# Down projection of the 16 4-bit steps in whole fp32 products, with a split ring of slices

**Profile.** How to read it: one execution, slowest core, us unless ns; L and a number is a source line. 1 busy time by engine, 2 the same in 40 slices (tenths; PEclk the granted TensorE clock), 3 DMA queues, 4 the chain that set the end, 5 groups by cost and what they waited for, 6 DMA issues and landing times. The chain is left out here.

```text
span 362.6 us, 4901 instructions; the slowest of 8 cores (357.6 to 362.6 us)
## 1 busy us (share of the span) xinstructions
PE 312.4 (86%) x1846; PEld 220.5 (61%) x1846; DVE 253.8 (70%) x327; ACT 194.1 (54%) x345; POOL 149.1 (41%) x130
## 2 busy tenths in 40 slices
PE   0696978689999999799998857998799977999996
PEld 0464757455645655455354526887677766888885
DVE  5897536789786876962456987799769999932113
ACT  1459372155577775677957623554279912363321
POOL 5334210012432503624122772669344756675430
PEclk9999999999999999989999985999899998999999
DMA  6700000140001001001300202225122120002001
GB/s 185 228 0 1 2 0 2 49 98 2 2 2 38 23 0 61 0 1 61 105 14 1 60 0 68 51 58 116 47 71 54 49 72 0 2 0 58 2 1 58
DMA packets 9967, 14.87 MB, mean 41 GB/s; under 512 B 2356, under 2 KB 5176, under 8 KB 9944
## 3 DMA queue, kind: packets, MB, share of 16 engines
q1 hardware_dynamic: 9944, 14.57, 15.1%
HBM read 13.97 MB, written 0.52 MB: 40 GB/s over the span
## 5 line engine op out<-in xcount | busy, mean ns | idle before, releaser
L676 DVE TENSOR_REDUCE kept_mx<-t_ps 128x2 f32<-128x1024 f32 x64 | 62.6, 1019 | 19.4 <-PE t_ps L661 18.3
L1056 ACT ACTIVATE t_pr<-t_ps 128x512 f32<-128x512 f32 (+3 forms) x128 | 49.5, 439 | 42.3 <-PE t_ps L1128 40.6
L1128 PE MATMUL t_ps<-kept_qs,kept_ks 128*128 128x512 f32 (+3 forms) x192 | 61.1, 386 | 5.0 <-ACT t_pr L1056 2.1
L1021 POOL TENSOR_SCALAR_AFFINE_SELECT t_pr<-t_pr 128x512 f32<-128x512 f32 x32 | 21.5, 672 | 95.7 <-ACT t_pr L1056 95.7
L661 PE MATMUL t_ps<-kept_ks,kept_qs 128*128 128x512 f32 (+3 forms) x160 | 46.3, 371 | 5.6 <-DVE kept_mx L676 5.6
L1128 PEld LDWEIGHTS t_ps<-kept_qs,kept_ks 128*128 128x128 f32 x192 | 34.0, 189 | 27.1 <-ACT t_pr L1056 15.8
L1323 POOL TENSOR_TENSOR b_fl<-b_gg,b_fh 128x512 fp32r<-128x512 f32 x23 | 34.2, 1488 | 31.8 <-ACT b_fh L1376 31.8
L1053 ACT ACTIVATE t_pr<-t_ps,kept_prefix 128x512 f32<-128x512 f32 x64 | 39.3, 689 | 13.1 <-PE t_ps L1128 12.7
L1112 PE MATMUL t_ps<-t_pr,kept_vv 128*32 128x512 f32 (+3 forms) x384 | 41.3, 502 | 1.8 <-POOL t_pr L1021 1.5
L1555 DVE TENSOR_TENSOR b_gg<-b_ps,b_gg 128x512 f32<-128x512 f32 x24 | 16.3, 678 | 36.6 <-ACT b_gg L1369 36.6
L661 PEld LDWEIGHTS t_ps<-kept_ks,kept_qs 128*128 128x128 f32 x160 | 26.9, 190 | 23.7 <-DVE kept_mx L676 18.9
(11 more groups left out here) (231 smaller groups left out, 736.1 us busy)
## 6 DMA issues: line engine op xcount, KB each, us to landing
early_stage<-in_w_swiglu SPq DMA_DIRECT2D x4, 512.0 KB, 4.0
early_stage<-in_gu_codes SPq DMA_DIRECT2D x8, 256.0 KB, 2.6
early_stage<-in_gu_scales SPq DMA_DIRECT2D x64, 32.0 KB, 2.0
a_xb<-in_x SPq DMA_DIRECT2D x2, 512.0 KB, 8.7
early_stage<-in_dn_codes SPq DMA_DIRECT2D x4, 256.0 KB, 2.6
early_stage<-in_dn_scales SPq DMA_DIRECT2D x32, 32.0 KB, 2.1
b_raw_out<-in_w_out SPq DMA_DIRECT2D x2, 512.0 KB, 3.9
a_raw<-in_w SPq DMA_DIRECT2D x1, 960.0 KB, 9.0
```

The costliest lines, as they stand in the source:

```text
L676: return nc.vector.tensor_reduce(dst, scores, AX_X, ALU.max)
L1021: nc.gpsimd.affine_select(out=d, in_=d, compare_op=ALU.is_ge, fill=0.0, base=0, pattern=[[0, G], [1, P]], channel_multiplier=-1)\
L1056: nc.scalar.activation(pr[:, k % P_SLOTS, i, off:CW], ps[:, score_bank(G * k + i), off:CW], ACT.Exp, scale=float(D) ** -0.5).then_inc(exp_ ...
L1128: nc.tensor.matmul(ps[:, score_bank(u), off:CW], ks[:, i % 2, g, kt * P:kt * P + P], qs[:, 2 * g + i // 2, c * CW + off:c * CW + CW], star ...
```

**Starting point.**

| | before |
|---|---|
| median of 3 runs | 364.79 us (362.91 to 365.47) |
| the profiled execution: own time, span | 364.36 us, 362.6 us |
| spans of the 8 cores | 357.6 to 362.6 us |
| busy share PE / PEld / DVE / ACT / POOL | 86 / 61 / 70 / 54 / 41 % |
| POOL L1323 (low part of f) | 23 of 128x512, 34.2 us busy, 1488 ns each |
| POOL L840 (low part of a slice), two buffers | 5 of 128x1024, 14.8 us busy, 2962 ns each |
| ACT L1376 (high part of f) | 24 of 128x512, 15.1 us busy, 628 ns each |

**Computes.**

```python
def _L1_ffn_ref(x, gate_W_packed, gate_scales, up_W_packed, up_scales, down_W_packed, down_scales):
    ...                       # MLP_DIM 2048, values from a 16-entry table times a scale per 32
    Wg = dequant_nvfp4(gate_W_packed, gate_scales)
    Wu = dequant_nvfp4(up_W_packed, up_scales)
    Wd = dequant_nvfp4(down_W_packed, down_scales)
    gate = jnp.einsum('th,nh->tn', xt, Wg)
    up = jnp.einsum('th,nh->tn', xt, Wu)
    gelu = jnp.tanh(0.7978845608028654 * (gate + 0.044715 * gate ** 3)) * gate * 0.5 + gate * 0.5
    inter = gelu * up
    out = jnp.einsum('tn,hn->th', inter, Wd)
x = x + _L1_attn_ref(xn, ...) + _L1_ffn_ref(xn, ...)
```

**Patch.** In the 16 4-bit steps the down projection is one fp32 matmul for each block of 128 rows instead of three fp32r ones: it reads gg and a whole dequantized slice. So f and the down slices are no longer split there; ScalarE writes the down slice whole into a ring of 2. The gate and up slices keep their split in a ring of 4. The split f of the 8 SwiGLU steps uses a ring of 2, in memory that the fifth place of the ring of slices had. `ORDER` is the identity. Waits follow the new counts.

```diff
--- before.py
+++ after.py
@@ -750,7 +750,7 @@
 NIBBLES = 2
 QUARTER = CW // P
 SLICES = 3 * MF // QUARTER
-RING = 5
+RING, DOWN_RING = 4, 2
 LOADS = 16 * (1 + P // BLOCK_ROWS)
 DQ = 4
 CODE_BITS = -(0x72 << 24)
@@ -774,9 +774,8 @@
     parts = stage[:, :].rearrange("p (s n) -> p s n", n=CW)
 
 
-    halves = [qs[:, i, :] for i in range(4)] + [ks[:, 0, i, :] for i in range(2)]
+    halves = [qs[:, i, :] for i in range(8)]
     columns = [ks[:, 1, i, :].rearrange("p (k s) -> p k s", k=KE) for i in range(2)]
-    halves += [qs[:, 4 + i, :] for i in range(4)]
     ring = [tuple(h.rearrange("p (e n) -> p e n", e=NIBBLES) for h in halves[2 * i:2 * i + 2]) for i in range(RING)]
     out_weights = [ks[:, i, 2:4, :].rearrange("p a (m e) -> p (a m) e", e=E) for i in range(2)]
     return {"qkvh": sb("qkvh", [P, KE, 3 * E], F32R), "qkvl": sb("qkvl", [P, KE, 3 * E], F32R),
@@ -790,7 +789,7 @@
             "at_done": sem("at_done"), "ah_done": sem("ah_done"), "al_done": sem("al_done"),
             "s1": sb("s1", [P, TT]), "s2": sb("s2", [P, TT]), "stats": sb("stats", [P, TT, 6]), "mv": sb("mv", [P, TT, 2]),
             "codes_in": [sem(f"codes_in{i}") for i in range(2)],
-            "dq": sem("dq"), "slice_hi": sem("slice_hi"), "slice_lo": sem("slice_lo"),
+            "dq": sem("dq"), "slice_hi": sem("slice_hi"), "slice_lo": sem("slice_lo"), "slice_whole": sem("slice_whole"),
             "ln": sem("ln"), "ln_pool": sem("ln_pool"), "rows_scaled": sem("rows_scaled"),
             "turned": sem("turned"), "x_hi_done": sem("x_hi_done"), "x_lo_done": sem("x_lo_done")}
 
@@ -816,7 +815,7 @@
     dve.wait_ge(early["codes_in"][i % 2], (i // 2 + 1) * LOADS)
     if i >= 2:
 
-        dve.wait_ge(early["slice_lo"], i - 1)
+        wait_slice(dve, early, i - 2)
     for e in range(NIBBLES):
         nc.vector.tensor_scalar(bits[:, e, :], early["codes"][:, i % 2, :], 28 - 4 * e, 3, ALU.logical_shift_left,
                                 ALU.arith_shift_right).then_inc(dq, 1)
@@ -829,14 +828,37 @@
                                    ALU.mult, ALU.mult).then_inc(dq, 1)
 
 
+def is_down(i):
+    return i % 3 == 2
+
+
+def split_slot(i):
+
+    return (2 * (i // 3) + i % 3) % RING
+
+
+def wait_slice(engine, early, i):
+
+    if is_down(i):
+        engine.wait_ge(early["slice_whole"], i // 3 + 1)
+    else:
+        engine.wait_ge(early["slice_lo"], i - i // 3 + 1)
+
+
 def hi_of_slice(nc, act, early, i):
     act.wait_ge(early["dq"], (i + 1) * DQ)
-    nc.scalar.activation(early["ring"][i % RING][0], early["bits"][i % 2].bitcast(F32), ACT.Copy).then_inc(early["slice_hi"], 1)
+    if is_down(i):
+        whole = early["down"][:, i // 3 % DOWN_RING]
+        nc.scalar.activation(whole, early["bits"][i % 2].bitcast(F32), ACT.Copy).then_inc(early["slice_whole"], 1)
+    else:
+        nc.scalar.activation(early["ring"][split_slot(i)][0], early["bits"][i % 2].bitcast(F32), ACT.Copy).then_inc(early["slice_hi"], 1)
 
 
 def lo_of_slice(nc, pool, early, i):
-    hi, lo = early["ring"][i % RING]
-    pool.wait_ge(early["slice_hi"], i + 1)
+    if is_down(i):
+        return
+    hi, lo = early["ring"][split_slot(i)]
+    pool.wait_ge(early["slice_hi"], i - i // 3 + 1)
     nc.gpsimd.tensor_tensor(lo, early["bits"][i % 2].bitcast(F32), f32(hi), ALU.subtract).then_inc(early["slice_lo"], 1)
 
 
@@ -1220,7 +1242,7 @@
 
 CUM_EPS = 1e-6
 STEPS = MF + MU
-FRING = 3
+FRING, SPLIT_RING = 3, 2
 SUM_LAG = 2
 Y_SIGNALS = 7
 KE2 = 2 * KE
@@ -1237,6 +1259,16 @@
 
 CUM_K_AT, CUM_V_AT, QUOT_AT, MUL_AT = EXP_AT + 1, EXP_AT + 2, EXP_AT + 3, EXP_AT + 6
 OUT_HI_AT = {15: 0, 17: 1}
+
+ORDER = list(range(STEPS))
+
+
+def split_before(u):
+    return sum(step >= MF for step in ORDER[:u])
+
+
+def place(step):
+    return ORDER.index(step)
 
 
 def phase_b(nc, w_out, packed, out, kept, early):
@@ -1260,7 +1292,8 @@
 
         xh, xl = early["ah"], early["al"]
         yh, yl = xh, xl
-        fh, fl = sb("fh", [P, FRING, CW], F32R), sb("fl", [P, FRING, CW], F32R)
+        fh, fl = (kept["ks"][:, 0, i, :].rearrange("p (s n) -> p s n", s=SPLIT_RING) for i in range(2))
+        early["down"] = sb("down", [P, DOWN_RING, NIBBLES, CW])
         gg = sb("gg", [P, FRING, CW])
         kk, qq, vo, kp = (sb(n, [P, KE, CW]) for n in ("kk", "qq", "vo", "kp"))
         wc, kc = sb("wc", [P, KE, CW]), sb("kc", [P, KE, CW])
@@ -1319,8 +1352,9 @@
             nc.gpsimd.memset(eps[:, :], RMS_EPS).then_inc(fixed, 1)
 
             def f_lo(u):
-                pool.wait_ge(fh_done, u + 1)
-                nc.gpsimd.tensor_tensor(fl[:, u % FRING, :], gg[:, u % FRING, :], f32(fh[:, u % FRING, :]), ALU.subtract)\
+                pool.wait_ge(fh_done, split_before(u) + 1)
+                slot = split_before(u) % SPLIT_RING
+                nc.gpsimd.tensor_tensor(fl[:, slot, :], gg[:, u % FRING, :], f32(fh[:, slot, :]), ALU.subtract)\
                   .then_inc(fl_done, 1)
 
             def out_lo(i):
@@ -1336,7 +1370,7 @@
                     nc.gpsimd.tensor_tensor(yl[:, :, :], qq[:, :, :], f32(yh[:, :, :]), ALU.subtract).then_inc(yl_done, 1)
                 if u - 1 in DEQUANT_AT:
                     lo_of_slice(nc, pool, early, DEQUANT_AT[u - 1])
-                if u < STEPS - 1:
+                if ORDER[u] >= MF and u < STEPS - 1:
                     f_lo(u)
                 if u == 0:
 
@@ -1358,22 +1392,25 @@
 
             def slot_free(i):
 
-                if i >= RING:
-                    q, kind = divmod(i - RING, 3)
-                    act.wait_ge((ug_ready, ug_ready, summed)[kind], QUARTER * (q + 1))
+                if i >= 3 * 2:
+                    act.wait_ge(summed if is_down(i) else ug_ready, place(QUARTER * (i // 3 - 1) - 1) + 1)
 
             def gate(u):
                 act.wait_ge(ug_ready, u + 1)
                 if u >= FRING:
-                    act.wait_ge(fl_done, u - FRING + 1)
+                    if ORDER[u - FRING] < MF:
+                        act.wait_ge(summed, u - FRING + 1)
+                    else:
+                        act.wait_ge(fl_done, split_before(u - FRING) + 1)
                 nc.scalar.activation(gg[:, u % FRING, :], ps[:, BANK_UG + 2 * (u % 2), :],
-                                     ACT.Gelu_apprx_tanh if u < MF else ACT.Silu).then_inc(act_done, 1)
+                                     ACT.Gelu_apprx_tanh if ORDER[u] < MF else ACT.Silu).then_inc(act_done, 1)
 
             def f_hi(u):
                 act.wait_ge(f_done, u + 1)
-                if u >= FRING:
-                    act.wait_ge(summed, u - FRING + 1)
-                nc.scalar.activation(fh[:, u % FRING, :], gg[:, u % FRING, :], ACT.Copy).then_inc(fh_done, 1)
+                k = split_before(u)
+                if k >= SPLIT_RING:
+                    act.wait_ge(summed, place(MF + k - SPLIT_RING) + 1)
+                nc.scalar.activation(fh[:, k % SPLIT_RING, :], gg[:, u % FRING, :], ACT.Copy).then_inc(fh_done, 1)
 
             def out_hi(i):
                 act.wait_ge(wout_in[i], 16)
@@ -1382,7 +1419,7 @@
             attention_hi(nc, act, early, (early["ah"],), NI - 1)
             hi_of_slice(nc, act, early, EARLY_SLICES)
             for u in range(STEPS):
-                if u:
+                if u and ORDER[u - 1] >= MF:
                     f_hi(u - 1)
                 if u == Y_AT:
                     act.wait_ge(quotient, Y_SIGNALS)
@@ -1480,47 +1517,57 @@
                     pe.wait_ge(early["x_lo_done"], KE)
                 if u >= 2:
                     pe.wait_ge(f_done, u - 1)
-                if u < MF:
-                    q, c = u // QUARTER, (u % QUARTER) * P
+                step = ORDER[u]
+                if step < MF:
+                    q, c = step // QUARTER, (step % QUARTER) * P
                     for i in range(2):
-                        if u % QUARTER == 0:
-                            pe.wait_ge(early["slice_lo"], 3 * q + i + 1)
-                        hi, lo = ring[(3 * q + i) % RING]
+                        if step % QUARTER == 0:
+                            wait_slice(pe, early, 3 * q + i)
+                        hi, lo = ring[split_slot(3 * q + i)]
                         for k in range(KE):
                             mm = three(nc, ps[:, BANK_UG + 2 * (u % 2) + i, :], hi[:, k, c:c + P], lo[:, k, c:c + P],
                                        xfh[:, k, :], xfl[:, k, :], k == 0, k == KE - 1)
                 else:
-                    if u == MF:
+                    if step == MF:
                         pe.wait_ge(yl_done, 1)
                     for i in range(2):
-                        w = (1 - i) * DFF + (u - MF) * P
+                        w = (1 - i) * DFF + (step - MF) * P
                         for k in range(KE):
                             mm = three(nc, ps[:, BANK_UG + 2 * (u % 2) + i, :], swh[:, k, w:w + P], swl[:, k, w:w + P],
                                        yh[:, k, :], yl[:, k, :], k == 0, k == KE - 1)
                 mm.then_inc(ug_ready, 1)
 
             def sum_out(u):
```

(42 more changed lines are left out.)

**Predicted.** VectorE and TensorE were taken to share the limit in the last 134 us. 10.7 us given back, less 5.2 of longer TensorE products and 0.7 for holes that stay, made 4.8 us less: 360.0 us, range 356 to 365.5.

**Outcome.** Change in run time: -1.5%.

| | before | after |
|---|---|---|
| median of 4 runs | 364.39 us (362.91 to 365.47) | 358.89 us (358.39 to 359.86) |
| ratio, 95% interval | | 0.985 (0.9819 to 0.9881) |
| the profiled execution: own time, span | 364.36, 362.6 us | 358.47, 356.7 us |
| spans of the 8 cores | 357.6 to 362.6 us | 352.3 to 356.7 us |

The kernel is 5.5 us (1.5%) faster. In some executions the cores of one die or both show a lower granted clock and the time is some per cent longer; every median in this text leaves those out.

A forecast was written before the change was run, and what follows sets the result against it.

The forecast's parts named there:

- The mechanism: Between 230 and 312 us, a dozen VectorE groups are stretched while GpSimd works; what goes was put at 10 us of VectorE time.
- ScalarE's copies are not on the chain themselves: The 16 rounding copies removed from ScalarE, 0.63 us each, were said not to be on the chain of waits themselves.
- TensorE's price: In the down products, a whole fp32 product of 512 columns occupies TensorE 0.43 us, 0.08 us more for each of 64 blocks.
- VectorE's saving is capped by TensorE: In the last 134 us TensorE is nearly full, so only its holes and slow clock give time back, less 5.2 us.
- TensorE's term: Longer fp32 products on 64 blocks cost TensorE 5.2 us, some 0.7 of it in the last two down steps.
- The slow clock: After TensorE's holes at 250 to 260 and 300 to 310 us, a granted clock of 0.83 costs another 1.7 us apiece.
- 10.0 us of gain: Holes and slow clock give back 4.9 and 3.8 us, 290 to 300 us about 2, less 0.7 for holes that stay.

**Why the prediction was right, and where its sum was not.**

**Main cause.** The change makes the kernel faster because GpSimd no longer runs large subtractions beside VectorE's work. With only those put back, as a load whose result nobody reads, the kernel took 365.0 us, against 358.9 for the changed kernel and 364.1 for the kernel before on the same chip; with GpSimd kept as busy, at the same places in its queue, by powers of 128x5 constants it took 357.3 us (365.3 before on that chip). VectorE's busy time follows: 253.8 us before, 241.5 after, 254.1 with the subtractions, 240.0 with the powers, always 327 instructions.

**The mechanism** was forecast: VectorE is stretched while GpSimd works, and its lateness makes holes in TensorE. It was put at 10 us of VectorE time; 12.3 us went, net of 2.5 us that came anew. With the subtractions back, a pair of shifts that began 1.2 us into a 4.38 us pair of GpSimd passes (128x1024 and 128x512) took 3.46 us and not 0.75, ending 0.3 us after the pair.

The Trainium skill ("SBUF — State Buffer", section "SBUF: two separate sides") says that GpSimd and a VectorE instruction in a two-port mode or with two SBUF inputs take a shared pair of ports by an exclusive lock held for the whole instruction, and that the other fully blocks. These shifts agree with it. The small powers do not: two shifts that began 1.1 us into one of 1.90 us took their usual 0.75 us, so the small power did not block them.

**That ScalarE's copies are not on the chain themselves** was right but for 1 us at most: with 16 copies and their waits back alone, the kernel took 359.2 us, 0.35 us more than after, and 1.0 us more from the product of step 0 to that of step 14.

**TensorE's price** for a whole fp32 product was right: 0.43 us forecast from the 592 ns of half an fp32 product of 512 columns, 0.433 measured (1.73 us for four), against 0.35 for three fp32r passes. The Trainium skill ("FP8 and Floating Point Precision", section "TensorE Precision Notes") counts four passes for true fp32; the trace shows two records for each product, each of which takes as long as nearly two fp32r passes of the same columns (0.216 against 0.117 us).

**The step that failed** is "VectorE's saving is capped by TensorE", with the 5.2 us of longer products charged in full. TensorE's term is mis-sized: with three fp32r passes back on TensorE and all else changed, the kernel took 356.8 us, only 2.1 us less than after. Counting the VectorE products of gate and up, one for each step: 1.1 us of the longer matmuls show between products 3 and 6, where TensorE sets the pace of the changed kernel. None shows from product 6 to 14, where the chain of waits runs through ScalarE and then VectorE and the longer matmuls fall into holes. Behind product 14, 0.8 us are bare, where 0.7 was forecast for the last two down steps.

**The slow clock** was charged at 1.7 us in each of two stretches (250 to 260 and 300 to 310 us, both at 0.83). It was read from one core. Before the change, cores 0, 2 and 6 had the granted clock at 0.83 from 250 to 260 us, and took 92.5 to 92.7 us from product 0 to 14; the other five took 89.8 to 90.6, two of them (1 and 5) with 0.83 from 300 to 310 us. So the first drop went with some 2 us on three cores, and the second with nothing that these spans show. After, all eight cores have the full clock in both stretches and take 81.74 to 81.77 us.

**What was missed**: work freed on GpSimd starts earlier and may collide elsewhere. GpSimd's residual add (128x1024) moved next to VectorE's shifts of the first down slice, which took 3.21 us for 0.75, and put off the first product by 2.5 us on all cores. With the add held back by one wait, the kernel took 357.3 us, 1.6 us less than after; without the wait, the changed kernel makes up 1.4 of the 2.5 us within the next two steps.

The forecast of 360.0 us came within 1.1 us, though partly by luck, as terms offset. It was 10.0 us of gain less 5.2 us of TensorE. By the times between the products, 10.5 us were won from product 0 to 14 where TensorE kept its old load (91.14 against 80.63 us). Of these go 1.9 us for TensorE's longer products, not 5.2, 2.5 us for the late first product, which were not in the sum, and 0.2 us behind product 14: some 6 us are left, 5.5 by the medians.

**What to carry to other kernels.**

Where VectorE is the limit, compare each of its instructions with the same one run while GpSimd is idle: the difference is what GpSimd's large passes cost, although no semaphore shows it and GpSimd has idle time. Taking such passes away can pay for more TensorE work, as far as that falls into TensorE's holes: look in the chain of waits for the stretches where TensorE sets the pace and charge the work there, not everywhere. Then look where the remaining GpSimd work moves in its queue, since one pass beside the wrong VectorE instruction can cost nearly its length again (2.5 us for a pass of 2.8 us here).

**What the runs showed of the hardware.**

- GpSimd's passes do not all disturb VectorE: 24 small powers (128x5, 1.2 to 2.1 us each) in place of the removed subtractions left it at 240.0 us busy, against 239.5 with the residual add held back and no powers. Beside the residual add (128x1024, 2.77 us) two shifts alone lost 2.46 us.
- Not every VectorE instruction is stretched: of the 24 gated products, which read one factor from PSUM, none took longer than 0.69 us before the change, while two shifts took up to 3.2 us.
- It also goes the other way. In the kernel after, a GpSimd subtraction that took 2.36 us in the clear took 3.07 us when it began beside a VectorE product of two SBUF tiles, and the two scans behind that took 4.59 us, where two scans of the same shape took 2.45 without a subtraction beside them:

```profile
285.12 1.22 DVE L1640 TENSOR_TENSOR b_vo<-b_vo,b_kk 128x1024 f32<-128x1024 f32 x1
286.25 4.59 DVE L1597 TENSOR_TENSOR_SCAN b_wc<-b_one,b_carry,b_kk 128x512 f32<-128x512 f32 x2
```

```profile
285.50 3.07 POOL L862 TENSOR_TENSOR kept_qs<-early_bits,kept_qs 128x1024 fp32r<-128x1024 f32 x1 [14.80 <-ACT kept_qs L854]
```

- The weight loads of the fp32 halves (190 ns) hid under the halves before them: 0.216 us from start to start of the matmuls.
